# Conditional weights loaded before the packing of q and k, and the packing split over four slots

**Profiler page.** The page is one execution under the profiler, slowest core; times in us unless marked ns, Lnnn a source line. Parts: engine busy times, 40 slices in busy tenths (PEclk is TensorE's granted clock), DMA queues, the critical chain, the costliest instruction groups (busy, mean ns, idle before and its releaser), DMA issues.

```text
span 975.7 us, 18459 instructions
## 1 busy us (share of the span) xinstructions
PE 859.2 (88%) x5962; PEld 725.2 (74%) x5962; DVE 741.7 (76%) x2441; ACT 608.5 (62%) x1247; POOL 168.5 (17%) x160
## 2 busy tenths in 40 slices
PE   2475989999989998999999898999989899898884
PEld 0354678887878787887888787878878787787773
DVE  3567767796969797787969697888879597959465
ACT  1133867766768685767668585767677686566320
POOL 2110103021212112030212122030302121201010
PEclk9986999999999999999999999999999899999987
DMA  6623546455554646355544546274556545452100
GB/s 205 195 87 120 167 149 183 138 162 149 162 154 145 173 140 158 99 163 154 166 150 156 151 148 179 92 179 134 161 156 163 148 128 163 133 173 63 50 23 21
DMA packets 147735, 137.57 MB, mean 141 GB/s; under 512 B 19298, under 2 KB 144803, under 8 KB 147636
## 3 DMA queue, kind: packets, MB, share of 16 engines
q1 hardware_dynamic: 147636, 136.33, 47.5%
HBM read 98.49 MB, written 4.23 MB: 105 GB/s over the span
## 4 chain that ended last, share of the span: by engine, by line
PE 33%; DVE 29%; SPq 17%; issue 10%; DMA 7%; ACT 3%; POOL 1%; DVEq 0%; POOLq 0%
SPq L371 7%; SPq L372 6%; DVE sc L833 6%; DMA wb<-in_wb 5%; PE front_bank L1031 4%; PE turn_bank L993 4%; PE back_bank L1008 4%; DVE ffT L925 3%; PE back_bank L1017 3%; PE attend_bank L1017 2%; PE front_bank L1201 2%; DVE pt L958 2%; PE context_bank L1047 2%; PE back_bank L1037 2%; SPq L306 2%
## 5 line engine op out<-in xcount | busy, mean ns | idle before, releaser
L526 ACT ACTIVATE sc<-sc,negmax 128x256 f32<-128x256 f32 x512 | 230.1, 499 | 39.4 <-DVE negmax L833 38.7
L833 DVE CUSTOM_DVE_ANT_0 sc<-score_bank,side 128x256 f32<-128x256 f32 x512 | 195.3, 419 | 56.0 <-PE score_bank L1096 48.2
L512 ACT ACTIVATE pt<-turn_bank 128x512 f32<-128x512 f32 x176 | 104.5, 594 | 160.2 <-PE turn_bank L993 128.9
L993 PE MATMUL turn_bank<-ident,sc 128*128 128x128 f32 x1024 | 160.9, 281 | 1.6 <-ACT sc L526 1.5
L993 PEld LDWEIGHTS turn_bank<-ident,sc 128*128 128x128 f32 x1024 | 127.2, 144 | 36.4 <-issue 14.7
L449 POOL TENSOR_TENSOR rstd<-var,half_neg 128x2 f32<-128x2 f32 x64 | 49.7, 777 | 490.1 <-DVE var L762 488.7
L1095 PE MATMUL score_bank<-ks,qs 128*128 128x256 f32 x512 | 124.0, 324 | 7.3 <-DVE negmax L833 6.5
L1037 PE MATMUL back_bank<-w,ffT 128*128 128x256 f32 x512 | 118.0, 379 | 0.0
L1037 PEld LDWEIGHTS back_bank<-w,ffT 128*128 128x128 f32 x512 | 97.1, 190 | 12.6
L1096 PE MATMUL score_bank<-mask_neg,ident_r 128*128 128x512 f32 x256 | 102.6, 401 | 0.0
L1095 PEld LDWEIGHTS score_bank<-ks,qs 128*128 128x128 f32 x512 | 79.7, 196 | 15.6 <-DVE negmax L833 8.1
(11 more groups left out here) (199 smaller groups left out, 1939.2 us busy)
## 6 DMA issues: line engine op xcount, KB each, us to landing
side<-in_side SPq DMA_DIRECT2D x128, 512.0 KB, 5.6
qs<-qh SPq DMA_DIRECT2D x128, 64.0 KB, 2.6
ks<-kh SPq DMA_DIRECT2D x128, 64.0 KB, 2.6
ks<-kl SPq DMA_DIRECT2D x128, 64.0 KB, 2.6
qs<-ql SPq DMA_DIRECT2D x128, 64.0 KB, 2.6
wb<-in_wb SPq DMA_DIRECT2D x16, 512.0 KB, 3.9
xN<-in_x SPq DMA_DIRECT2D x16, 256.0 KB, 5.7
ada<-ada_rows SPq DMA_DIRECT2D x16, 256.0 KB, 6.0
```

What stands on the lines that cost most here:

```text
L512: e.activation(pt[:, h % NP2, :, :], two(tbank[h % 2]), ACT.Copy).then_inc(copied[h % 4], 1)
L526: i = e.activation(sc[:, h % NS, q, :], sc[:, h % NS, q, :], ACT.Exp, bias=negmax[:, q, h:h + 1], scale=-1.0)
L833: i = e.tensor_tensor_reduce(sc[:, s % NS, q, :], two(sbank[s % 2])[:, q, :], side[:, (H * X.i + s) % NSIDE, q, :], -1.0, 3.4e38, ALU.add, ...
L993: i = e.transpose(tbank[h % 2][:, k * S + q * P:k * S + q * P + P], sc[:, h % NS, q, k * P:k * P + P], ident[:, :])
```

**Starting point.**

| what | value |
|---|---|
| median of 3 runs | 980.39 us (974.18 to 983.8) |
| profiled execution, its own time | 977.65 us |
| span of the profile | 975.7 us, granted TensorE clock 0.957 of full speed |
| TensorE matmul busy | 859.2 us, 88% |
| VectorE busy | 741.7 us, 76% |
| ScalarE busy | 608.5 us, 62% |
| chain that ended last | TensorE 33%, VectorE 29%, SyncE's queue 17%, issue 10%, DMA 7% |

**Task.**

```python
x = L0(x)    # down 256->64, gelu, a 64x64 expert chosen by domain, up 64->256, residual, layernorm
x = L1(x)    # adaptive layernorm; attention below; feed-forward 256->1024->256, residuals
x = L2(x)    # one of three MLPs, chosen per sample by `condition`; residual, layernorm
x = L3(x)    # products with grids, finite differences along both axes, max(., 0)

# attention in L1: 16 heads of 16 columns
scores = q @ k.T / sqrt(16) + attention_bias      # the bias is (16, 16, 256, 256), drawn in full
scores = where(mask, -inf, scores)
ctx    = softmax(scores) @ v

# L2, by the sample's condition c
c == 0: gelu(x @ w1_nr + b1) @ w2_nr + b2
c == 1: gelu(x @ w1_tsr + b1) @ w2_tsr + b2
c == 2: gelu(gelu(x @ w1_sr + b1) @ w2_sr + b2) @ w3_sr + b3
```

**Modification.** In slot 0 the load of `wb` is issued before the packing of half 1. The packing of each half is issued in four parts of four transfers, by block b, in four slots one after another (0 to 3, and 9 to 12), with both values of u inside a block. The same transfers are made.

```diff
-            def stack(x, prev, m):
+            def stack(x, prev, m, blocks):
                 if prev is not None:
                     head(e, scored, prev, HM * m + HM - 1)
-                for u in range(2):
-                    at = slice(64 * u, 64 * u + 64)
-                    for b in range(NBLK):
+                for b in blocks:
+                    for u in range(2):
+                        at = slice(64 * u, 64 * u + 64)
                         to = slice(64 * u + DH * b, 64 * u + DH * b + DH)
                         q_, k_ = (ql if b >= 2 else qh), (kl if b % 2 == 1 else kh)
...
-                    if s == 0 and X:
-                        stack(X, B, 1)
-                    if s == 1 and T:
+                    if s == 0 and T:
                         kind = e.value_load(ids_ok[0:1, 2, bass.ds(T.i, 1)], min_val=0, max_val=NC2 - 1)
                         wait(e, ev["e_ready"], T.p)
                         e.dma_start(wb[:, :, :], d["wb"][bass.ds(kind, 2)].rearrange("c (k p) n -> p (c k) n", p=P)).then_inc(ld_kind, 16)
+                    if s in (0, 1, 2, 3) and X:
+                        stack(X, B, 1, (s,))
...
-                    if s == 9 and F:
+                    if s in (9, 10, 11, 12) and F:
                         e.wait_ge(ev["ql_ready"], F.n)
                         e.wait_ge(ev["kl_ready"], F.n)
-                        stack(F, X, 0)
+                        stack(F, X, 0, (s - 9,))
```

**Forecast.** The prediction took the load of wb to bound a step: 30.5 us of idle time and about 5 us of slow clock go, some 6 us come back, so 980.4 - 30 = 950 us, range 934 to 968.

**Effect.** Faster: a run takes 4.8% less time than it did.

The changed kernel takes 932.65 us (median of 4 runs, 929.62 to 934.29) against 979.09 us for the kernel before (median of 4). The ratio is 0.9523, with a 95% interval of 0.9468 to 0.9577: faster by 46.4 us. The profiled execution took 931.85 us, its span 930.1 us.

A forecast was written before the change was run, and what follows sets the result against it.

The forecast's parts named there:

- The load of wb bound a step: Where the change acts, SyncE's late load of wb bounds a step; TensorE idles 30.5 us for it, in 13 of 16 samples.
- The load lands well in time: Moved ahead of the packing, wb is issued near 428 and lands near 432 us, before TensorE's arrival at about 440.6.
- The packing does no harm: Packing issued by about 440 us, some 10 us ahead of slot 8, half 0 by about 416; neither becomes a limit.
- About 5 us of the 10 us of slow clock: In TensorE's product with wb, about 10 us went to a lower granted clock; about 5 us of it goes away.
- Some 6 us come back as waits for ScalarE and VectorE: Some 6 us return as waits for ScalarE and VectorE, next in line behind the product; VectorE is busy 76%.

**Why the prediction was wrong in size.**

The forecast was 950 us with a range of 934 to 968; the kernel takes 932.65 us, 1.35 us below the range. The main cause of the gain is that the load of the conditional weights (wb) no longer arrives after TensorE wants it. With the load alone moved ahead, and the packing issued whole as before, the kernel took 933.31 us.

- **The load of wb bound a step: right.** A step was a loop: VectorE's last score, then SyncE's queue with a side load, sixteen packing transfers and the load of wb (3.83 us to land), TensorE's product, and the work behind it back to VectorE. TensorE stood idle 30.5 us for wb in 13 samples; after the change it never does. How early the load is does not matter once it is early enough: behind eight packing transfers, landing some 4 us before it was needed, it gave 930.12 us; behind all sixteen and a side load it gave 994.98 us. One time was read early: TensorE's arrival at the product in one sample was put at 440.6 us, where its last score matmuls only start; they end at 440.99. Nothing hangs on these 0.4 us.
- **The load lands well in time: right, though it takes longer.** It was forecast to land some 5.4 us behind the side load, and to be in time even 3 us later. By the median it lands about 8.1 us behind it (issued 1.34 us behind, 6.8 us to land).
- **The packing does no harm: right.** It was forecast that splitting it or issuing it later creates no new limit. With or without the split, the kernel is at 930 to 933 us, and TensorE is busy 667.5 of 674 us in the middle of the run. The split is not free on the DMA engines, though: its transfers' packets took 59.8% of the 16 engines' span instead of 47.5% for the same bytes, and a packing transfer landed in 3.9 to 4.3 us instead of 2.6. With the load first and the packing whole it was 51.2% and 2.6 to 2.7 us. None of that is on the path; why the order of the split costs more is open.
- **"About 5 us of the 10 us of slow clock": the first step that failed, a term of the sum too small.** The prediction priced the clock from the matmuls of the product with wb alone, at 10 us, and then halved it. All of that came back, 41.6 to 30.2 us, 11.4 us. The low clock also reached past the product: in one sample the transposes and the gather behind it took 1.06 us each in place of 0.60. Over twelve samples in the middle of the run, TensorE's busy time fell from 617.41 to 600.70 us: 16.7 us, 1.4 us per sample. Over the whole run it fell by 15.7 us, 859.2 to 843.5. That sum differs between executions: with the load behind eight packing transfers it was 848.8 us, though over twelve samples in the middle it was 600.67 us, so the difference lies at the two ends of the run.
- **"Some 6 us come back as waits for ScalarE and VectorE": the second step that failed, a term too large.** Nothing came back in the middle of the run: over the twelve samples TensorE's idle time for anything but wb was 3.1 us before and 3.2 us after. Over the whole run 30.5 us of wait went and all idle time fell by 29.9 us (116.5 to 86.6), so 0.6 us came back, at the ends. VectorE's busy share of 76% was read as a limit close behind, but in the steps before it was itself waiting for TensorE's late work: its copies of the transposed scores waited 46.6 us for TensorE before and 3.9 us after, 60.9 us in the kernel with the load behind the whole packing and a side load, and 37.2 us in the one with useless matmuls in the wait. When the product came earlier, so did VectorE's inputs. VectorE's wait for ScalarE's q did grow (15.3 to 33.6 us), but TensorE's own wait for what VectorE makes of it is 1.8 us, once, in both kernels.
- **The sum, put right:** over the twelve samples, 28.3 us of wait for wb and 16.7 us of matmul time go, 45.0 us, and the products lie 44.9 us closer (648.77 to 603.92). Over the whole run 29.9 us of idle time and 15.7 us of matmul time make the 45.6 us by which the spans differ; the medians differ by 46.4. Against the forecast of 30, some 11 us of the miss are the clock and some 5 the waits that did not come back.

That the clock fell because of the idle time is shown by a run that kept wb as late as before and filled the wait with useless matmuls: 973.24 us, 0.5% below the kernel before (ratio 0.9927 to 0.9975), with the product at 30.8 us in place of 41.6, and over twelve samples in the middle 600.6 us of matmul time besides the useless ones, in place of 617.41. The granted clock of 0.50 behind a wait is the lower of TensorE's two levels, 1.2 GHz of 2.4. The Trainium skill (TensorE: Matmul & The Clock Gate, "What's actually happening") says that a clock gate picks between these two by how busy the array has been; the traces here agree, with 0.50 behind a wait of 3.16 us for wb and 1.00 on average from 165 to 839 us once there is none.

The load itself got slower, from 3.9 to 6.8 us of landing time, and this costs nothing. It is now issued 1.34 us behind a side load of 512 KB; issued 6.21 us behind it, with packing transfers between, it took 4.0 us. The Trainium skill (DMA: Bandwidth & Descriptors, "Rules for kernel authors") advises to issue a DMA early and to wait on it late; the trace agrees: issued ahead of the packing, the load lands about 6 us before TensorE wants it, and the wait is gone.

**What to carry to other kernels.**

In an in-order queue of transfers, put first the one whose consumer comes first: ten microseconds of cheap issues ahead of an urgent load are ten microseconds of its latency. Price a wait of TensorE twice, as idle time and as the slower matmuls behind it, and count the second over everything that runs until the clock is back, not over the waiting instruction alone. Before a gain is discounted for the next engine in line, look at what that engine's own idle time waits for: if it is the same late work, the discount can be close to nil (here 0.6 us, where 6 were put).

**What the runs showed of the hardware that was not expected.**

The length of a wait does not by itself tell whether the clock falls: a wait of 1.88 us was followed by a product of 3.31 us, and one of 2.72 us by a product at the full 1.97 us. Adding 37.1 us of useless matmuls made the kernel 4.8 us faster in the median (0.5%; ratio 0.9927 to 0.9975). With the packing split and the load behind all of it, wb was issued 0.46 us later in each step than in the kernel before, and the run took 17 us more: TensorE waited 7.1 us more for wb, its matmuls took 12.0 us more, as 12 of 13 products instead of 7 ran below full clock, and its other idle time was 2.7 us less. A load of 512 KB issued 1.34 us behind another of 512 KB landed in 6.8 us, and with 6.21 us and eight packing transfers between them in 4.0 us.
